# Two pairs of groups counted ahead of the gathered bodies, node loads moved behind it, and one GpSimd wait taken out of the second layer

### What does this kernel compute?

```python
edge_index = jnp.stack([src, dst])
x = _layernorm(x + L0(x, edge_index, edge_type_9, ...))
x = _layernorm(x + L1(x, fc_weight, attn, eps, src, dst))

def L0(h, ...):
    msg = h[src] @ W_msg.T + b_msg + edge_embed[clip(edge_type)]
    messages = segment_sum(msg, dst, N)
    return gru_cell(messages, h)

def L1(feat, ...):
    proj = feat @ fc_weight.T
    el, er = proj[src], proj[dst]
    e = sum(leaky_relu(el + er, 0.2) * a, -1)
    gate = sigmoid(sum(el * er, -1))
    w = sigmoid(e * gate)
    neigh = segment_sum(feat[src] * w[:, None], dst, N) / max(deg, 1)
    return (1 + eps) * feat + neigh
```

### What was edited?

`LEAD` goes from 1 to 2, so that two pairs are counted ahead of the rounds and none behind; VectorE's wait for the zeroed sums moves to its first addition, TensorE's behind the two pairs. The loads of `nodes` leave the trips of the gathered bodies, and all full tiles come in one transfer that is issued behind the last trip. In layer 1 GpSimd's wait for `er_done` behind each chunk is gone.

```diff
-FLUSH = 3
-LEAD = 1
+LEAD = 2
...
                     with every_left(sp) as k:
...
-                        if ft >= QUAD:
-                            at_tile = sp.snap(tile, min_val=0, max_val=ft - QUAD)
-                            sp.dma_start(nodes[:, bass.ds(at_tile, QUAD), :],
-                                         x[bass.ds(at_tile * NODES, QN), :].rearrange("(t p) f -> p t f", p=NODES)
-                                         ).then_inc(nodes_in, 16)
...
+                    sp.wait_ge(nodes_set, 1)
+                    if ft:
+                        sp.dma_start(nodes[:, 0:ft, :], x[0:ft * NODES, :].rearrange("(t p) f -> p t f", p=NODES)
                                      ).then_inc(nodes_in, 16)
                     if fr:
                         sp.dma_start(nodes[0:fr, ft, :], x[ft * NODES:N, :]).then_inc(nodes_in, 16)
...
+                    sp.wait_ge(nodes_in, 16 * ((ft > 0) + (fr > 0)))
...
+                            if g_first_added(k, h):
+                                dve.wait_ge(zeroed0, 2 * NPAD // PIECE + 1)
...
                     make_pair(0, True)
-                    dve.wait_ge(zeroed0, 2 * NPAD // PIECE + 1)
+                    for k in range(1, LEAD):
+                        make_pair(k, False)
                     with dve.Fori(0, ROUNDS) as r:
                         for p in range(ROUND):
                             make_pair(ROUND * r + p + LEAD, False, p, r)
-                    with dve.Fori(ROUNDS * ROUND + LEAD, PAIRS) as k:
-                        make_pair(k, False)
...
                                 pool.indirect_dma_start(
                                     got[:, c, i, :], None, rows,
                                     bass.IndirectOffsetOnAxis(ap=idx1[:, c, i:i + 1], axis=0)
                                 ).then_inc(gathered[c], 16)
-                            pool.wait_ge(er_done, NS * k + c + FLUSH + 2)
-                            pool.sem_inc(chunk_begun, 1)
```

More of the change, by code:

```diff
@@ L692, in graph_layers @@
             assert len(TILE_AT) == GROUP * PER_ROUND and max(TILE_AT) < 2 * CG * ROUND
-            assert LEAD + ROUNDS * ROUND < PAIRS and 2 * CG * ROUND == SPACE * PER_ROUND
+            assert LEAD + ROUNDS * ROUND == PAIRS and 2 * CG * ROUND == SPACE * PER_ROUND
             @contextmanager
@@ L718, in _ @@
                     sp.wait_ge(tables_out, 48)
[L719 to L723, removed]
+                    body, bodies, tmp = (sp.alloc_register(f"{name}_left") for name in ("body", "bodies", "tmp"))
                     sp.reg_mov(body, sp.value_load(skip_i[0:1, 0:1], min_val=1, max_val=MAXB))
@@ L736, in _ @@
                         sp.dma_start(at_now[0:1, 0:1], first_of[:, bass.ds(at_body, 1)]).then_inc(body_in, 16)
-                        if ft >= QUAD:
-                            at_tile = sp.snap(tile, min_val=0, max_val=ft - QUAD)
-                            sp.dma_start(nodes[:, bass.ds(at_tile, QUAD), :],
-                                         x[bass.ds(at_tile * NODES, QN), :].rearrange("(t p) f -> p t f", p=NODES)
-                                         ).then_inc(nodes_in, 16)
-                            sp.reg_alu(tile, tile, QUAD, op=ALU.add)
-                            sp.reg_alu(tmp, tile, ft // QUAD * QUAD, op=ALU.is_lt)
-                            sp.reg_alu(tile, tile, tmp, op=ALU.mult)
                         for c in range(NC):
@@ L752, in _ @@
                         sp.reg_alu(body, body, tmp, op=ALU.mult)
-                    if ft % QUAD:
-                        t = ft // QUAD * QUAD
-                        sp.dma_start(nodes[:, t:ft, :], x[t * NODES:ft * NODES, :].rearrange("(t p) f -> p t f", p=NODES)
+                    sp.wait_ge(nodes_set, 1)
+                    if ft:
+                        sp.dma_start(nodes[:, 0:ft, :], x[0:ft * NODES, :].rearrange("(t p) f -> p t f", p=NODES)
                                      ).then_inc(nodes_in, 16)
@@ L758, in _ @@
                         sp.dma_start(nodes[0:fr, ft, :], x[ft * NODES:N, :]).then_inc(nodes_in, 16)
-                    trips = sp.value_load(trips_i[0:1, 0:1], min_val=1, max_val=2 * MAXB)
-                    sp.wait_ge(nodes_in, 16 * (ft >= QUAD) * trips + 16 * ((ft % QUAD > 0) + (fr > 0)))
-                    sp.sem_inc(body_begun, 1)
+                    sp.wait_ge(nodes_in, 16 * ((ft > 0) + (fr > 0)))
                 @block.gpsimd
@@ L840, in _, with g_first_added @@
                     dve.reg_mov(last_at, 0)
+                    def g_first_added(k, h):
+                        return isinstance(k, int) and k == 1 and h == 0
                     def make_pair(k, first, p=None, r=None):
@@ L940, in _ @@
                     copy_pair(0, True)
+                    for k in range(1, LEAD):
+                        copy_pair(k, False)
                     with act.Fori(0, ROUNDS) as r:
@@ L943, in _ @@
                             copy_pair(ROUND * r + p + LEAD, False, p, r)
-                    with act.Fori(ROUNDS * ROUND + LEAD, PAIRS) as k:
-                        copy_pair(k, False)
                     copy_sums(CGN - 2, 0)
@@ L1023, in _ @@
                     count_pair(0, True)
+                    for k in range(1, LEAD):
+                        count_pair(k, False)
                     pe.wait_ge(zeroed0, 2 * NPAD // PIECE + 1)
@@ L1027, in _ @@
                             count_pair(ROUND * r + p + LEAD, False, p, r)
-                    with pe.Fori(ROUNDS * ROUND + LEAD, PAIRS) as k:
-                        count_pair(k, False)
                     ready(CGN - 1)
```

### What does the profiler show before the change?

One profiled execution on the slowest core, in us unless ns is written; L12 is line 12 of the kernel. 1 busy time (PEld: TensorE's weight loads), 2 busy tenths in 40 slices (PEclk: granted clock), 3 DMA queues, 4 the chain that ended last, 5 costly groups with the idle time before them and its releaser, 6 DMA issues. The chain is left out here.

```text
span 4325.6 us, 65622 instructions
## 1 busy us (share of the span) xinstructions
PE 2286.6 (53%) x13842; PEld 1825.0 (42%) x13842; DVE 2528.9 (58%) x12793; ACT 1624.8 (38%) x3531; POOL 2097.8 (48%) x2223
## 2 busy tenths in 40 slices
PE   2566657575756784444444444444444444454444
PEld 1354535353534444444444334434444344444443
DVE  7343434343535265666666666666666666666666
ACT  2232324242423334434334343433434333343434
POOL 3424242424343102565656556555556655555552
PEclk9777878687878896666566666665656766655665
DMA  7112121111111005444444444444444444444443
GB/s 146 54 33 55 34 55 34 53 35 52 37 49 41 18 29 174 128 131 121 132 127 132 128 124 136 120 132 128 129 129 125 135 122 130 130 130 128 122 133 95
DMA packets 366344, 426.75 MB, mean 99 GB/s; under 512 B 174451, under 2 KB 252157, under 8 KB 366220
## 3 DMA queue, kind: packets, MB, share of 16 engines
q0 software_dynamic: 103728, 266.13, 21.4%
q1 hardware_dynamic: 260280, 158.47, 14.0%
q10 hardware_dynamic: 2212, 0.60, 0.1%
HBM read 401.27 MB, written 23.70 MB: 98 GB/s over the span
## 5 line engine op out<-in xcount | busy, mean ns | idle before, releaser
L1460 POOL DMA_INDIRECT got<-rows,idx x1624 | 1542.8, 950 | 1105.1 <-issue 736.5
L1631 PE MATMUL sum_ps<-whot,got 128*128 128x128 f32 x3264 | 757.1, 407 | 1176.4 <-DVE whot L1474 471.4
L1631 PEld LDWEIGHTS sum_ps<-whot,got 128*128 128x128 f32 x3264 | 653.6, 298 | 1269.3 <-DVE whot L1474 508.2
L778 POOL DMA_INDIRECT got<-x_rows,idx x532 | 512.1, 963 | 815.0 <-DMA idx<-src_rows 651.1
L929 ACT CAST work<-c_ps 128x318 bf16<-128x318 f32 x1092 | 451.7, 431 | 914.6 <-remote 511.9
L956 PE MATMUL span_ps<-x_parts,work 128*126 128x393 bf16 x2756 | 661.9, 352 | 0.0
L1624 PE MATMUL er_ps<-win,hot_t 128*128 128x128 bf16 x4932 | 535.7, 287 | 231.8 <-issue 119.2
L1005 PE MATMUL c_ps<-right,left 128*128 128x318 bf16 x1092 | 338.0, 317 | 544.5 <-issue 315.8
L1624 PEld LDWEIGHTS er_ps<-win,hot_t 128*128 128x128 bf16 x4932 | 481.4, 136 | 269.4 <-issue 133.3
L1530 DVE CUSTOM_DVE_ANT_0 small_rows<-got,er_ps 128x128 f32<-128x128 f32 x1624 | 383.1, 283 | 355.2 <-DMA got<-rows,idx 186.5
L1474 DVE TENSOR_SCALAR whot<-iota_f,dl,w_s 128x128 f32<-128x128 f32 x1632 | 470.6, 359 | 66.3 <-issue 64.1
(11 more groups left out here) (240 smaller groups left out, 2122.2 us busy)
## 6 DMA issues: line engine op xcount, KB each, us to landing
work<-dst_row SPq DMA_DIRECT2D x413, 256.0 KB
got<-rows,idx POOLq DMA_INDIRECT x1624
win<-parts SPq DMA_DIRECT2D x118, 96.0 KB
got<-x_rows,idx POOLq DMA_INDIRECT x532
idx<-src_rows SPq DMA_DIRECT2D x413, 2.0 KB
parts<-split SPq DMA_DIRECT2D x13, 384.0 KB, 5.3
nodes<-in_x_dram SPq DMA_DIRECT2D x19, 256.0 KB
x_rows<-x_parts SPq DMA_DIRECT2D x2, 2320.5 KB
```

The costliest lines, as they stand in the source:

```text
L778: pool.indirect_dma_start(got[:, c, i, 0:3 * D], None, x_rows, bass.IndirectOffsetOnAxis(ap=idx[:, c, i:i + 1], axis=0)).then_inc(gathered ...
L1460: pool.indirect_dma_start(got[:, c, i, :], None, rows, bass.IndirectOffsetOnAxis(ap=idx1[:, c, i:i + 1], axis=0)).then_inc(gathered[c], 16)
L1631: mm = pe.matmul(sum_ps[:, 0:P], got[:, c, i, D:2 * D], whot[:, c, i, :], start=(c == 0 and i == 0), stop=(c == NS - 1 and i == STEP - 1))
```

### What were the times without the change?

| | us |
|---|---|
| median of 3 runs (4319.59 to 4330.23) | 4319.98 |
| the profiled execution, its own time | 4327.36 |
| its span in the profile | 4325.6 |
| VectorE busy (58% of the span) | 2528.9 |
| TensorE matmuls busy (53%) | 2286.6 |
| GpSimd busy (48%) | 2097.8 |
| from 1660 to 4240 us (layer 1): VectorE busy | 1703.09 of 2580 |
| from 1660 to 4240 us: GpSimd busy | 1521.53 of 2580 |
| from 110 to 1262 us (counting): TensorE matmuls busy | 729.42 of 1152 |
| from 110 to 1262 us: VectorE busy | 489.03 of 1152 |

### Did it help?

The kernel now needs 1.9% less time.

The changed kernel takes 4244.81 us (median of 8 runs, 4225.09 to 4267.92), against 4321.18 us for the kernel before beside it. The ratio is 0.9811, 95% interval [0.9784, 0.9837], 76 us less by the medians and some 80 us by the ratio. Its profiled execution took 4254.17 us, its span is 4252.1 us.

What follows compares the result with a forecast made beforehand. GpSimd was taken to pace layer 1, and turns of gathering and summing to bound the counting; 22 - 5 + 20 - 5 = 32 us off 4320 gave about 4288 us, 8 times in 10 between 4190 and 4325.

Steps and rivals of the forecast that it cites:

- the term for the node loads: Counting, last body: the 3.2 MB load of x now meets its gather; 5 us charged for this and the pair moved ahead.
- the front pair: Counting's start: the pair moved ahead fills the wait for the first gather, but its rounds start a few us later.
- Layer 1's part of the sum: Layer 1 without GpSimd's wait: 22 us gained at the start, 5 us given back, 20 us gained in the steady part.
- The start of layer 1: Layer 1's first chunks: GpSimd fills the other six buffers early, 22 us gained; meeting the stores may give 5 us back.
- The steady part: Layer 1 after its start: a third of the 64.5 us ascribed to the spreading is gained, 20 us.
- the pauses behind every eight transfers: GpSimd's gaps in layer 1: mostly not due to the wait, expected to stay; otherwise up to 180 us would go.
- the pair behind: Counting's end: it already hid under the last body's gather from 1391.27 on, so its going buys nothing.
- TensorE's 20.85 us in the counting: Counting: read as TensorE standing for rows, a sign that turns of gathering (28 transfers, 35 us) and summing bind it.

### Why was the prediction right in direction and less than half of the gain?

The kernel became some 80 us faster, where I had forecast 32 us. The main cause is two parts of the change, each by itself: the node loads (of x into `nodes`) taken out of the bodies' trips (alone 0.9933 of before, 29 us) and GpSimd's wait taken out of layer 1 (alone 0.9925, 32 us). Together, with the pairs left where they were, they gave 0.9874 [0.9852, 0.9896]. The step that failed is the term for the node loads: a charge of at most 5 us, where they gave over a third of the gain.

**The node loads were booked as a cost, and they were a gain.** The prediction's sum held only that the one load of x "now meets" the last body's gather, with a charge of 5 us for this and the front pair; that each of the 19 bodies' trips loses a load was left out. But SyncE issued that load ahead of each body's index loads, GpSimd's gather waits for the indices, and TensorE sums only what is gathered, so what delays the indices is paid once a body. From the last small load ahead of it to the first gather it took 4.79 us before and 3.06 us after, in the mean of 18 bodies (3.56 us with the loads alone taken out); a body fell from 71.03 to 69.48 us. With the load kept in the trip, bytes and all, but issued behind the indices, the kernel still took 0.9959 of before and 69.56 us a body. All traces agree: the three with the load ahead of the indices show 71.01 to 71.55 us a body, the five without it there 69.00 to 70.46 us. The one large load behind the last trip held nothing up: it is issued at 1395.43 us, TensorE sums the last body only at 1436.63 us, and the GRU's first use of `nodes`, at 1446.19 us, had ScalarE as its last releaser and not the load.

**Layer 1's part of the sum came out nearly right, by two errors that cancel.** I forecast 37 us for it (22 - 5 at the start, 20 in the steady part); it became 35.1 us shorter, and the wait alone gave 32 us. That is luck, as the next two steps show.

**The start of layer 1 gave nothing where I had counted 17 us of gain.** I took 22 us for the chunks that GpSimd can gather early, less 5 us for the stores that they meet. The early gathers did come, but five chunks and not the seven that the buffers would hold, since the program lets GpSimd be only five chunks ahead of the sums. And VectorE couldn't use them sooner: its first chunk waits for the target rows, which are loaded only behind the 13 stores of `parts`, and these were issued over 30.98 us in place of 15.10 us. VectorE began 42.5 us behind the first gather against 26.9 us. It then caught up on the chunks that lay ready, and 200 us behind the first gather it had done as much as before, 216 instructions of its first step in both traces; GpSimd was 5 us ahead, not 22. The slow stores go with the early gathers: VectorE began at 40.6 to 42.5 us in the three traces without the wait, and at 26.4 to 26.9 us in the five with it. The Trainium skill ("DMA: Bandwidth & Descriptors", section "Issuing engines are not separate DMA queues") says that transfers issued by different engines run on the same 16 DMA engines and interleave. The trace agrees with that, by the 30.98 us against 15.10 us for the stores, which SyncE issues beside GpSimd's gathers.

**The steady part was sized too small.** I counted 20 us, a third of the 64.5 us that the trace laid to the spreading of target rows. From VectorE's 101st rows to the end the layer became 35.7 us shorter. On another occasion, side by side on one chip and with the node loads moved in both, the layer took 2581.4 us without the wait and 2625.5 us with it (the second also had both pairs ahead), 44.1 us less. VectorE waited 179.9 us for gathered rows before and not at all after. Only a part of that came back as time, and idle time ahead of its weights grew from 64.1 to 181.9 us. My reading that the pauses behind every eight transfers would stay was half right: there are as many, 185 before and 188 after, but they shrank from 3.03 to 2.82 us each, 31 us in all, and that is most of the gain. In the five traces with the wait they are 2.94 to 3.03 us long in the mean, in the three without it 2.66 to 2.82 us, so they were in part the wait's, and the trace, which names the wait as the last releaser for 64.5 us only, did not show it.

**The pairs came to nothing, as the sum had it, but not for the reason given.** I held that the pair behind hid under the last body's gather. It did not: the stretch from the last body's load to the GRU fell by 31.4 us without it. But the front pair was not hidden either and cost 20.4 us ahead of the second body. Alone, the two pairs ahead gave 0.9993 [0.9975, 1.0011].

**One row was read for more than it says.** I took TensorE's 20.85 us in the counting for a wait for rows. The row names ScalarE's copy as what ended it, and ScalarE had stood still for 22.16 us itself before this copy, with `remote` as the releaser, which names no engine and no transfer:

```profile
1359.81 0.43 ACT L929 CAST work<-c_ps 128x318 bf16<-128x318 f32 x1 [22.16 <-remote]
```

That the rows were what both waited for isn't shown.

What stays open is what the pairs are worth beside the other parts. The three parts alone multiply to 0.9852, and the whole is 0.9811, about 0.4% less; against the kernel with the other two parts (0.9874) it is 0.6%, and with the node loads moved in both the pairs made 0.9901 of 0.9933, 0.3%. With both pairs ahead and the node loads moved, the gather came 3.06 to 3.13 us behind the last small load in the mean, where with the pairs as before it was 3.56 to 3.67 us, as every third body lost about 1.5 us more there. But the time of a body did not follow (69.31 us against 69.00 us on one chip), and the GRU began only 3.2 us earlier, so the traces do not show where a gain would come from. The whole was timed on another occasion than the parts, and layer 1 with the wait in it took 2669.2 us on the first occasion, 2647.0 to 2655.0 us on the second and 2625.5 us on the third.

### What carries over to other kernels?

In a loop where a load, a gather and a sum follow each other, look at what a queue issues between the last thing that releases it and the load that the loop waits for; a load that nobody needs yet belongs behind it, even if it is small. A wait that makes one engine keep step with another can cost although it is seldom named as the last releaser: look also at who waits for what that engine makes. When a wait goes, ask what the engine will now do at the start, and whose transfers it meets there; a head start is worth something only if the next engine can use it. And judge a sum term by term: here a part of it came out right from two wrong terms.

### What did the runs show of the hardware?

GpSimd's indirect transfers of 128 rows of 1 KB go out every 1.25 us, but in layer 1 mostly eight in a row and then a pause, 2.8 to 2.9 us in the median with the wait and 2.5 to 2.7 us without it. With rows of 768 bytes in the counting, the 28 of a body mostly went out without a pause (before, 10 gaps of over 0.5 us within all 19 bodies). What makes the pause wasn't found.

While such transfers are going out, the other engines stop at times for some microseconds for no reason that the profile names. In 16 bodies of the counting before, TensorE was busy 38% of the time while GpSimd gathered and 90% between its gathers; how much of the difference is waiting for rows wasn't taken apart. In the changed kernel TensorE only had matmuls with resident operands left behind the last round, and still did this, in its timeline:

```profile
1411.72 0.49 PE L945 MATMUL span_ps<-x_parts,work 128*126 128x393 bf16 x1 [1.61 <-issue]
...
1413.82 0.49 PE L945 MATMUL span_ps<-x_parts,work 128*126 128x393 bf16 x1 [1.61 <-issue]
...
1416.62 0.49 PE L945 MATMUL span_ps<-x_parts,work 128*126 128x393 bf16 x1 [2.31 <-issue]
...
1425.02 3.44 PE L945 MATMUL span_ps<-x_parts,work 128*126 128x393 bf16 x10 [0.21 <-issue]
```

From 1406 to 1421 us, while GpSimd gathered, one matmul came in about 2 us; soon behind the last transfer ten took 3.44 us. But earlier in the same gather, from 1398.10 us on, 34 such matmuls took 7.73 us, so gathering alone isn't the reason, and none was found. Such stops would account for why the pair behind the rounds did not hide under the last body's gather; no run took them apart.
